# A graph transformer layer whose scores, softmax chain and weighted sums of three successive groups share one turn

**Trace summary.** The page is one execution under the profiler, slowest core; times in us unless marked ns, Lnnn a source line. Parts: engine busy times, 40 slices in busy tenths (PEclk is TensorE's granted clock), DMA queues, the critical chain, the costliest instruction groups (busy, mean ns, idle before and its releaser), DMA issues. The chain is left out here.

```text
span 5527.6 us, 79914 instructions
## 1 busy us (share of the span) xinstructions
PE 4018.7 (73%) x16038; PEld 2990.1 (54%) x16039; DVE 2697.7 (49%) x9963; ACT 867.2 (16%) x2343; POOL 3235.2 (59%) x3401
## 2 busy tenths in 40 slices
PE   2566666666677777768878878886777787778778
PEld 1344444444444444447766667664555565556556
DVE  8444444433333333336666666664444444444444
ACT  4100000001111111111111111111222222222222
POOL 2577777767777766637655655652644444444441
PEclk6687787777777777767777877777888888888888
DMA  4544444444444444324433333331322332332231
GB/s 145 148 130 128 128 130 130 131 116 133 132 135 133 132 121 124 118 66 124 111 100 97 103 101 96 102 90 55 103 81 83 85 84 81 84 85 82 82 86 43
DMA packets 323582, 585.74 MB, mean 106 GB/s; under 512 B 82891, under 2 KB 216070, under 8 KB 322950
## 3 DMA queue, kind: packets, MB, share of 16 engines
q0 software_dynamic: 159744, 440.25, 29.5%
q1 hardware_dynamic: 144153, 125.73, 7.4%
q10 hardware_dynamic: 19056, 12.87, 0.8%
HBM read 514.81 MB, written 63.78 MB: 105 GB/s over the span
## 5 line engine op out<-in xcount | busy, mean ns | idle before, releaser
L844 POOL DMA_INDIRECT g_G<-t,srcI x1664 | 1595.7, 959 | 1299.5 <-ACTq L1407 579.0
L548 POOL DMA_INDIRECT g_G<-t,srcI x1664 | 1598.7, 961 | 550.8 <-issue 501.8
L715 PE MATMUL g_ps<-g_G,g_oh 128*128 128x256 f32 x3328 | 980.9, 452 | 265.8 <-DMA g_G<-t,srcI 230.2
L715 PEld LDWEIGHTS g_ps<-g_G,g_oh 128*128 128x128 f32 x3328 | 749.4, 231 | 504.2 <-issue 268.5
L1224 PE MATMUL g_psA<-g_win,g_ohT 128*128 128x257 f32 x1664 | 611.5, 461 | 108.9 <-DVE g_L L948 108.8
L600 DVE TENSOR_SCALAR g_oh<-iota,g_relx,g_wx 128x128 f32<-128x128 f32 x1664 | 465.0, 363 | 308.8 <-PE g_ps L715 294.7
L948 DVE CUSTOM_DVE_ANT_0 g_junk<-g_G,g_psA 128x257 f32<-128x257 f32 x832 | 351.5, 423 | 427.6 <-PE g_psA L1224 397.0
L1239 PE MATMUL g_ps<-g_G,g_ohp 128*128 128x257 f32 x1664 | 539.9, 414 | 1.0 <-ACT g_ohp L1372 1.0
L1239 PE MATMUL g_ps<-g_Gp,g_oh 128*128 128x264 f32 x1664 | 521.5, 474 | 0.0
L1224 PEld LDWEIGHTS g_psA<-g_win,g_ohT 128*128 128x128 f32 x1664 | 349.8, 225 | 236.9 <-DVE g_L L948 168.7
L934 DVE TENSOR_SCALAR g_oh<-iota,g_relx 128x128 f32<-128x128 f32 x1664 | 425.5, 299 | 72.7 <-DVE g_run L1115 35.4
(11 more groups left out here) (256 smaller groups left out, 3727.2 us busy)
## 6 DMA issues: line engine op xcount, KB each, us to landing
g_G<-t,srcI POOLq DMA_INDIRECT x3328, 2.8
g_own<-t SPq DMA_DIRECT2D x159, 128.0 KB, 2.2
t<-g_t SPq DMA_DIRECT2D x53, 132.0 KB
g_rec<-t SPq DMA_DIRECT2D x53, 132.0 KB
g_rec<-h SPq DMA_DIRECT2D x53, 128.5 KB, 2.7
x<-g_o SPq DMA_DIRECT2D x53, 128.5 KB
g_rec<-x SPq DMA_DIRECT2D x53, 128.5 KB, 2.4
t<-g_t4r SPq DMA_DIRECT2D x53, 128.5 KB, 2.5
```

The lines of the kernel that those rows point to most:

```text
L548: pool.indirect_dma_start(G[:, b, u, :], None, table, IOA(ap=m.srcI[:, g * UW + u:g * UW + u + 1], axis=0)).then_inc(s_g[b][u // QW], 16)
L715: last = nc.tensor.matmul(ps[:, 0:D], oh[:, u, :], G[:, b, u, :], start=(u == 0), stop=(u == UW - 1))
L844: pool.indirect_dma_start(G[:, b, u, :], None, table, IOA(ap=m.srcI[:, g * UW + u:g * UW + u + 1], axis=0)).then_inc(s_g[b], 16)
```

**Timings so far.**

| what | value |
|---|---|
| median of 3 runs | 5534.28 us (5526.35 to 5538.5) |
| the profiled execution | 5529.34 us, span 5527.6 us |
| TensorE busy, whole span | 4018.7 us (73%) |
| GpSimd busy | 3235.2 us (59%) |
| VectorE busy | 2697.7 us (49%) |
| ScalarE busy | 867.2 us (16%) |
| mean granted TensorE clock | 0.777 of full speed |
| the transformer layer | its first gather is issued at 3819.81 us; it runs to the end |

**Computes.**

```python
q, k, v = x1 @ Wq + bq, x1 @ Wk + bk, x1 @ Wv + bv
logits2 = einsum('ec,ec->e', q[d2], k[s2]) / sqrt(256)
m = segment_max(logits2, d2); e = exp(logits2 - m[d2])
alpha2 = e / (segment_sum(e, d2)[d2] + 1e-16)
out = segment_sum(v[s2] * alpha2[:, None], d2) + x1 @ Wskip + bskip
return x + prelu(out, prelu2_a)
```

**Modification.** The transformer layer gets a function of its own. A turn `body(k)` now has the scores of group k, the softmax chain of group k - 1 and the weighted sums of group k - 2, with the pieces of the chain placed between the scores. The weights are multiplied into the one-hots in place (four groups of one-hots, no `ohp`). Gathers and their buffers are released and awaited by quarters of a group. Two table entries are packed into one that is loaded once. There are 54 turns instead of 53, the first and last of them partly filled. Tiles that only earlier layers use are freed before this layer. The GCN and GAT layers keep their code.

```diff
--- before.py
+++ after.py
...
+def load_pack(nc, m, eng, g):
+
+    both = eng.value_load(m.ctw[0:1, bass.ds(g * TW + TW - 1, 1)]) & TABLE_BITS
+    bounded = lambda v, lo, hi: nc.s_assert_within(v, lo, hi, skip_runtime_bounds_check_because=TABLE_FITS)
+    return bounded(both & 63, 1, NT), bounded(both >> 6, 0, NT)
+
...
+def transformer_layer(nc, m):
...
+        G = sb("G", [P, NBW, UW, RW])
+        oh, ohT, ohx = sb("oh", [P, 4, UW, P]), sb("ohT", [P, UW, P]), sb("ohx", [P, UW, P])
...
+        def passes(eng, body):
+
+            for k in range(3):
+                body(k, k // NBW, k // 2, k % NBW)
+            with eng.Fori(0, (NGW - 4) // NBW) as t:
+                for j in range(3, 3 + NBW):
+                    body(t * NBW + j, t + j // NBW, t * 2 + j // 2, j % NBW)
+            for k in range((NGW - 4) // NBW * NBW + 3, NGW + 2):
...
+        def parts(k):
+            if not isinstance(k, int):
+                return True, True, True, True
+            return k < NGW, 1 <= k <= NGW, k >= 2, k + 1 < NGW
...
+            for g in range(NGW):
+                b = g % NBW
+                if g >= NBW:
+                    pool.wait_ge(s_ok, g - NBW + 1)
+                for u in range(UW):
+                    if g >= NBW and u % QW == 0:
+                        pool.wait_ge(s_aq, (g - NBW) * NQ + u // QW + 1)
+                    pool.indirect_dma_start(G[:, b, u, :], None, m.t4, IOA(ap=m.srcI[:, g * UW + u:g * UW + u + 1],
+                                                                           axis=0)).then_inc(s_g[b][u // QW], 16)
+
...
+        @block.vector
...
+            def row_ends(k, r):
+                dve.wait_ge(s_run, k + 1)
+                hold(m, dve)
+                nc.vector.tensor_tensor(In[:], run[:, 0:P], mkr[:, r, 258:386], ALU.add).then_inc(s_In, 1)
+                dve.wait_ge(s_Lb, k + 1)
+                hold(m, dve)
+                nc.vector.tensor_tensor(Out[:], Lb[:, 1:P + 1], mkr[:, r, 259:387], ALU.add).then_inc(s_s2, 1)
+                dve.wait_ge(s_In, k + 1)
+                hold(m, dve)
+                nc.vector.tensor_copy(run[:, 0:1], run[:, P:P + 1]).then_inc(s_cpy, 1)
...
+                if logits and agg:
+                    dve.wait_ge(s_z, k - 1)
+                if lead:
+                    dve.wait_ge(s_relx, k + 2)
+                for u in range(UW):
+                    q = u // QW
+                    if logits:
+                        if u % QW == 0:
+                            dve.wait_ge(s_g[b][q], kq * GL + GL)
+                        dve.wait_ge(s_pa, k * UW + u + 1)
+                        if u >= 2:
+                            dve.wait_ge(s_pu, k * UW + u - 1)
+                        dot(b, u, L[:, r], s_pu)
+                    if lead:
+                        if u % QW == 0 and not (isinstance(k, int) and k < 3):
+                            dve.wait_ge(s_aq, (k - 3) * NQ + q + 1)
+                            hold(m, dve)
+                        last = hot(b + 1, u)
+                        if u % QW == QW - 1:
+                            last.then_inc(s_oh, 1)
+                    if agg and u == 1:
+                        node_sum(n2)
+                    if agg and u == 2:
+                        node_inverse(n2)
+                    if agg and u == 3:
+                        node_scale(n2)
+                    if chain and u == 4:
+                        row_forward(k - 1, r1, khp)
+                    if chain and u == 5:
+                        row_backward(r1)
+                    if chain and u == 6:
+                        row_ends(k - 1, r1)
+                    if lead and u == 7:
+                        dve.wait_ge(s_oh, (k + 1) * NQ)
+                        hold(m, dve)
+                        nc.vector.tensor_copy(relx[:, r], cols(m.relW, k + 2)).then_inc(s_relx, 1)
+                    if chain and u == 8:
+                        edges(k - 1)
+                    if chain and u == 9:
+                        maxima(k - 1)
+                        differences(k - 1, r1)
+                    if agg and u == 11:
+                        node_halves(n2)
+                    if agg and u == 12:
+                        node_join(n2)
+                    if chain and u == 13:
+                        carry_column(k - 1, r1)
+                if logits:
+                    dve.wait_ge(s_pu, k * UW + UW)
+                    hold(m, dve)
+                    logits_more(k, b, nwin, xb, xb2)
+                    nc.vector.tensor_tensor_scan(F[:], m.mk01[:, bass.ds(k, 1), 0].rearrange("p a u -> p (a u)"), L[:, r], -BIG,
+                                                 ALU.add, ALU.max).then_inc(s_F, 1)
+                    dve.wait_ge(s_F, k + 1)
+                    hold(m, dve)
+                    nc.vector.tensor_tensor_scan(W[:, ::-1], m.mk01[:, bass.ds(k, 1), 1].rearrange("p a u -> p (a u)"), F[:, ::-1], -BIG,
+                                                 ALU.add, ALU.max).then_inc(s_s1, 1)
+                if agg:
+                    aggregate_more(k - 2, nwin2, xb2, xb + nwin - 1 + xb2)
+
...
+        @block.tensor
...
+                def score(u):
+                    if u % QW == 0:
+                        pe.wait_ge(s_oT, k * NQ + u // QW + 1)
+                    if u >= 2:
+                        pe.wait_ge(s_pu, k * UW + u - 1)
+                    nc.tensor.matmul(psA[:, u % 2, 0:RW], ohT[:, u, :], win[:, r, :], start=True, stop=True).then_inc(s_pa, 1)
+
+                def add(u):
+                    if u == 0:
+                        pe.wait_ge(s_ev, n2 + 1)
+                        hold(m, pe)
+                    if u % QW == 0:
+                        pe.wait_ge(s_gp, (k - 2) * NQ + u // QW + 1)
+                    if u == UW - 1:
+                        pe.wait_ge(s_scol, k - 1)
+                        nc.tensor.matmul(ps[0:1, 0:RW], scol[:, b % 2:b % 2 + 1], stage[:], start=False, stop=False)
+                    last = nc.tensor.matmul(ps[:, 0:RW], oh[:, b2, u, :], G[:, b2, u, :], start=(u == 0), stop=(u == UW - 1))
+                    if u % QW == QW - 1:
+                        last.then_inc(s_aq, 1)
+
+                def row_turn():
+                    pe.wait_ge(s_s1, k)
+                    hold(m, pe)
+                    nc.tensor.transpose(psR[0:1, 0:P], W[:, 0:1], m.ident[:])
+                    nc.tensor.transpose(psR[0:1, P:2 * P], W[:, UW - 1:UW], m.ident[:]).then_inc(s_rt, 1)
+
+                def row_back():
+                    pe.wait_ge(s_s2, k)
+                    hold(m, pe)
+                    nc.tensor.transpose(psB[:, 0:1], In[:], m.ident[0:1, 0:1])
+                    nc.tensor.transpose(psB[:, 1:2], Out[:], m.ident[0:1, 0:1]).then_inc(s_bt, 1)
+
+                def carry_factor():
+                    pe.wait_ge(s_exp, k)
+                    hold(m, pe)
+                    nc.tensor.matmul(psF, m.ones[0:1, :], p[0:1, r1, UW:UW + 1], start=True, stop=True).then_inc(s_pf, 1)
+
...
+                for s in range(UW + 2):
+                    if logits and s < UW:
+                        score(s)
+                    if agg and s >= 2:
+                        add(s - 2)
+                    if chain and s == 2:
+                        row_turn()
+                    if agg and s == 4:
+                        node_turn(n2)
+                    if lead and s in (6, 10, 14):
+                        turn_hot(k + 1, b + 1, (s - 6) // QW)
+                    if chain and s == 7:
+                        row_back()
+                    if agg and s == 8:
+                        node_multiply(n2)
+                    if chain and s == 12:
+                        carry_factor()
+                if lead:
+                    turn_hot(k + 1, b + 1, NQ - 1)
...
+        @block.scalar
...
+            def weigh(us, src, r, s_to):
+                for u in us:
+                    last = nc.scalar.activation(src[:, u, :], src[:, u, :], ACT.Copy, scale=p[:, r, u:u + 1])
+                last.then_inc(s_to, 1)
+
+            def weigh_quad(q, b, r):
+                weigh(range(q * QW, q * QW + QW), oh[:, b], r, s_gp)
+
...
+                if agg:
+                    node(n2)
+                if lead:
+                    evict(ohT, 0, (k + 1) * NQ, s_T, s_oT)
+                    evict(ohT, 1, (k + 1) * NQ, s_T, s_oT)
+                if chain:
+                    act.wait_ge(s_z, k)
+                    if not (isinstance(k, int) and k < 3):
+                        act.wait_ge(s_pf, k - 2)
+                    hold(m, act)
+                    nc.scalar.activation(p[:, r1], z[:], ACT.Exp).then_inc(s_exp, 1)
+                    act.wait_ge(s_exp, k)
+                    hold(m, act)
+                    weigh_quad(0, b1, r1)
+                    weigh_quad(1, b1, r1)
+                if lead:
+                    evict(ohT, 2, (k + 1) * NQ, s_T, s_oT)
+                if chain:
+                    weigh_quad(2, b1, r1)
```

(46 more changed lines are left out.)

346 lines of the change are left out of this document (added).

**After the run.** New time over old: 0.9307, so faster.

| | before | after |
|---|---|---|
| median | 5532.88 us (4 runs) | 5150.05 us (4 runs, 5143.78 to 5152.97) |
| ratio | | 0.9307, interval 0.9291 to 0.9323 |
| TensorE busy, whole span | 4018.7 us | 3854.9 us |
| layer's first gather to the end of the span | 1708 us | 1321 us |

A forecast was written before the change was run, and what follows sets the result against it. TensorE was to bound the last stage: 20.6 us of work plus 2.8 us make a 23.4 us turn, against 31.8. 52 turns save 437 us, about 10 come back: 5534 - 437 + 10, about 5,107; predicted 5,105 us, range 5,040 to 5,200.

The forecast's parts named there:

- the softmax chain no longer stops scores and sums: Last stage, end of each turn: chain pieces go between the following group's scores, removing the wait; 52 turns save 8.4 us each.
- The slow clock: Last stage: TensorE, half idle at the turn's serial end, falls to clock 0.50; removing the wait removes this too.
- TensorE as the new bound: Last stage after the change: TensorE sets the turn's length, 23.4 us, above the gathers' 20.0.
- 20.6 us of TensorE's work at full clock: Each turn of the last stage: TensorE's 24.8 busy us at a mean clock of 0.83, restated at full clock.
- 2.8 us of gaps: Each turn after: estimated addition for table loads, branches and moments where VectorE's two score buffers hold a score back.
- GpSimd's 20.0 us: Each turn of the last stage: 16 gathers of 0.95 us with 0.30 us between them, below the 23.4 us turn.
- all turns were taken as alike: Last stage: one turn length for all 52 turns, 31.8 us before and 23.4 us after.
- The turn before: Last stage before the change: 44 turns fit into 1,400 us, so one takes 31.8 us.
- 437 us: Last stage: total saving of 52 turns at 8.4 us each.
- The layer's first and last turns, counted as 10 us: One further, partly filled turn and two first turns paced by their gathers give back about 10 us.
- The other side: Finer handshakes keep TensorE's clock at 0.50: a turn takes 44 us, the kernel about 6,150 us; chance of slower 0.03.

**Why the prediction came out inside its range, 45 us low.**

**The main cause: the softmax chain no longer stops scores and sums.** This was forecast, and it holds. With the rest of the change kept but the whole chain put behind the turn's last score and sum again (two of ScalarE's evictions moved with it), the kernel took 5427.22 us against 5150.05: 277 of the 383 us hang on where the chain stands. Before, TensorE, VectorE and ScalarE passed one row of maxima to each other between the last sum of a turn and the first score of the next, and no score or sum ran for 8.2 us. Now each piece lies between a score and a sum that don't need it, and costs TensorE 0.2 to 0.3 us.

**The slow clock as the smaller part.** The prediction said that removing the wait would also remove the slow clock. The granted clock of the layer did rise from 0.83 to 0.96. In the trace before it was 0.50 from 4604 to 4614 us in a turn of 31 us; over an ordinary turn after it was 1.00. With ten unread matmuls a turn added to the kernel before, in the places where TensorE stood idle, the clock was 0.98 and the kernel 78 us faster, with every wait of the chain still there. So the clock was worth at least 78 us in the kernel before. By my estimate it was worth at most 173 us, by which TensorE's busy time in the layer fell with the same number of matmuls; the other 214 of the layer's 387 us are idle time of TensorE, so waiting is the larger part.

**TensorE as the new bound: right, and the ordinary turn's length near in part by luck.** The forecast was 20.6 us of TensorE's work at full clock and 2.8 us of gaps, 23.4 us a turn. An ordinary turn took 22.5 us, of which TensorE was busy 21.65 at a clock of 1.00, and 0.9 us were gaps. So the work was counted 1.0 us too low and the gaps 1.9 us too high, and the two errors partly cancel. The work was too low mainly because busy time was multiplied by the mean clock of all time, 0.83: a third of the time before lay at 0.50, but only 28% of TensorE's busy time (summed over half microseconds from 4148 to 5409 us). GpSimd's 20.0 us stayed below the turn, as forecast.

**The step that failed: all turns were taken as alike.** The layer runs as a loop of four turns, and each jump back to its head costs time that the sum did not have as a term. After the change, in the pass read closely, that turn takes 30.1 us and the next 24.4, 9.4 us more than two ordinary ones; over all eleven jumps the mean is 10.0 us. TensorE waits 6.7 us for no semaphore and then works at 0.50 of its clock. Spread over four turns it is 2.5 us, and the mean turn is 25.0 us, not 23.4. With the 54 turns written out the kernel took 5059.54 us, 90 us less, and the long turns were gone. The trace has ten packets of instructions in the 16 us around the jump against three in 15 us of an ordinary turn; whether the engines wait for these packets, no run shows.

**An error that partly cancelled it.** The turn before was counted as 1,400 us over 44 evictions, 31.8 us. Read off from one turn to the same turn of the next pass it is 129.7 us for four, 32.4 us, since the jump cost the kernel before too: 36.2 us against 30.8 to 31.5. (The 1,400 us also ended in shorter turns, of 28.5 to 30.3 us, behind the loop.) So 52 turns saved about 52 x 7.43 = 387 us, where the prediction had 437. The layer's first and last turns, counted as 10 us, gave back about 4, as 383 us were measured. 50 us less those 6 us is, but for rounding, the 45 us by which 5,105 missed 5,150.

**The jump became dearer.** Before, it cost about 5 us (36.2 against 31.2); after, 10. In both traces TensorE's idle time at the jump ends at no semaphore (5.3 us before, 6.7 us after), with more packets of instructions than elsewhere (8 in 16 us against 2 before). My reading, which no run tested: before, the idle stretch replaced waits that the turn had anyway (an ordinary turn idles 1.3 us in the same place) at a clock that was at 0.50 already; after, there is no such slack, and the full clock is lost with it.

**Where the last 105 us come from is located, but its cause not tested.** With chain, next transposes, the steps at the turn's head and the separate table loads all put back, the kernel took 5432.06 us, still 105 us below the kernel before. That the chain handles the group of the turn before does not shorten its stop: from the row transposes to the first score it is 8.17 us, against 8.24 before, where the row transposes began 0.1 us after the last sum. The difference lies in the first scores: until the clock was back at 1.00 they took 6.56 us before and 3.93 us then, 2.6 of the 3.1 us by which an ordinary turn was shorter. In the trace before, VectorE stood idle 4.7 us until TensorE's matmul for the carry factor at 4607.36 us, which came behind the table loads; then came the carry column and the node's steps, and the first dot product began 2.7 us after the first score. Both score buffers were full by then, and TensorE waited 1.1 us. In the kernel with chain and head put back that matmul stood at the end of the turn before, and the first dot product began 0.7 us after the first score. This fits the moved matmul as the cause; no run moved it alone, nor took apart weights in place and gathers by quarters.

**The other side.** The way to be slower was that the clock would stay at 0.50 throughout; it was at 0.96.

**What to carry to other kernels.**

A chain of small steps that several engines pass between them should lie a turn behind the work that feeds it, with each step between two pieces of the bounding engine's work; the same steps in one lump cost 277 us here, though all the work was already a turn apart. Before a turn's time is summed up, read several turns in a row: a mean over a window hid that one turn in four was 5 us longer. Work at full clock is TensorE's busy time weighted by the clock of each stretch, not by the mean clock of the window: here an ordinary turn's 25.36 busy us with 28% of them, the layer's share, at 0.50 give 21.8, the mean clock of 0.83 gives 21.0, and the turn after had 21.65 at 1.00. Once the chain's waits were gone, the loop's jump back was, at 6.7 us, the largest idle stretch left here, and 11 jumps were worth 90 us to write out.

**What the hardware showed that was not expected.**

- A jump back over four turns of straight code left TensorE idle for 6.7 us and cost 8.8 to 11.4 us in all, with the slow clock behind it. Written out, the same turns ran at 22.4 to 22.6 us, but for five that lost 2.8 to 5.1 us each; in the one looked at, with no more instruction packets than in the turn before it.
- Ten matmuls a turn that nobody reads made a kernel 1.4% faster (0.986, 0.9843 to 0.9876): they took away no wait, and the granted clock rose from 0.83 to 0.98.
- Steps of VectorE placed ahead of a turn's first dot product were no dearer (5432.06 us) than between the dot products (5456.02 us), when the chain stood at the turn's end; the table loads were apart in the first and packed in the second.
